# Attention with recurrent state: the rms factors are turned by VectorE and written out in four pieces instead of turned by TensorE

## The diff under test

`rms` gets 32 columns, of which 16 are zero. VectorE transposes the 128x32 tile in its four blocks of 32x32, each in place: block i of `turned` holds the 16 factors, in its first 16 partitions, for tokens 32i to 32i+31. Four transfers of 2 KB (16 rows of 128 bytes) put the blocks into `factors`. TensorE's transpose R, its turn in the PJ banks, and ScalarE's copy to `rT` are gone. VectorE's transpose stands behind `pq_stage(g + 1)`, so in the middle of the slot, where R and the copy stood at its end. The wait for the factors in DRAM counts all four transfers; the read into `spread` is as before.

```diff
@@ -29,23 +29,23 @@
     assert D == P and DK == P and T == BANK and H == 2 * HB and NT == 4
     SCALE = 1.0 / float(np.sqrt(DK))
     NR = 2 * H
+    BLK = 32
 
 
 
     def slot_jobs(g):
         s, j = divmod(g, NT)
         a = [("A", g + 2, k) for k in range(4)] if g + 2 < NG else []
-        r = [("R", g + 2)] if g + 2 < NG else []
         b = [("B", g + 1, i) for i in range(2)] if g + 1 < NG else []
         p = [("P", s + 1, h) for h in range(H)] if s + 1 < NSEQ else []
         if j == 2:
-            return a + b + p[:HB] + r
+            return a + b + p[:HB]
         if j == 3:
-            return a + p[HB:HB + 2] + b + p[HB + 2:] + r
-        return a + b + r
+            return a + p[HB:HB + 2] + b + p[HB + 2:]
+        return a + b
 
     order = [("A", g, k) for g in range(2) for k in range(4)]
-    order += [("R", 0), ("R", 1)] + [("P", 0, h) for h in range(H)] + [("B", 0, 0), ("B", 0, 1)]
+    order += [("P", 0, h) for h in range(H)] + [("B", 0, 0), ("B", 0, 1)]
     for g in range(NG):
         order += slot_jobs(g)
     job = {key: n for n, key in enumerate(order)}
@@ -124,8 +124,8 @@
         squared = wqk_in
         ssq = pair("ssq", [P, NR])
         ln_ms = sb("ln_ms", [P, NR])
-        rms = [sb(f"rms{i}", [P, NR]) for i in range(4)]
-        rT = pair("rT", [NR, P])
+        rms = [sb(f"rms{i}", [P, BLK]) for i in range(4)]
+        turned = pair("turned", [P, BLK])
         spread = pair("spread", [P, NR, P])
         vp = pair("vp", [P, HW])
         v_scale = sb("v_scale", [P, H])
@@ -252,6 +253,7 @@
 
         SPLIT_JOBS = (1, 2, 3, 4, 5, 6, 9, 10)
         SETUP = [BK[0][:, :], BK[1][:, :], SC[:, 0:BANK], SC[:, BANK:2 * BANK]]
+        FACTORS = 16 * P // BLK
         NSMALL = 16 * 8
 
         def split_dst(n, hi):
@@ -282,10 +284,13 @@
             sp.dma_start(xs[1][:, :, :], x[1].rearrange("(j p) d -> p j d", p=P)).then_inc(x_in[1], 16)
 
             def spread_stage(g):
-                sp.wait_ge(proj_read, job["R", g] + 1)
-                sp.dma_start(factors[g].rearrange("(r t) -> r t", r=NR), rT[g % 2][:, :]).then_inc(factors_out, 16)
+                sp.wait_ge(turned_ready, g + 1)
+                rows = factors[g].rearrange("(r t) -> r t", r=NR)
+                for i in range(P // BLK):
+                    sp.dma_start(rows[:, i * BLK:(i + 1) * BLK], turned[g % 2][i * BLK:i * BLK + NR, :])\
+                        .then_inc(factors_out, 16)
                 need(sp, lin_ready, g - 1)
-                sp.wait_ge(factors_out, 16 * (g + 1))
+                sp.wait_ge(factors_out, FACTORS * (g + 1))
                 sp.dma_start(spread[g % 2][:, :, :].rearrange("p r t -> p (r t)"),
                              factors[g].partition_broadcast(P)).then_inc(spread_in, 16)
 
@@ -355,12 +360,6 @@
                     products(pb, [(a_hi[:, cols], xT_hi[par][:, :]),
                                   (a_hi[:, cols], xT_lo[par][:, :]),
                                   (a_lo[:, cols], xT_hi[par][:, :])])
-
-            def R(g):
-                if g < NG:
-                    pb = begin(("R", g))
-                    pe.wait_ge(rms_ready, g + 1)
-                    pe.transpose(pb[0:NR, 0:P], rms[g % 4][:, :], ident[:, :]).then_inc(proj_filled, 1)
 
             def setup_job(n):
                 need(pe, setup_read, n - 3)
@@ -526,10 +525,8 @@
             setup_job(6)
             for k in range(4):
                 A(1, k)
-            R(0)
             pe.wait_ge(wo_loaded, 16)
             setup_job(7)
-            R(1)
             setup_job(8)
             pe.wait_ge(wv_loaded, 16)
             pe.wait_ge(setup_read, 7)
@@ -584,7 +581,6 @@
                     first_factor(s + 1, 2)
                     first_factor(s + 1, 3)
                 increment(g, 1)
-                R(g + 2)
             turn(NG - 1)
             attend(NG - 1)
             assert issued[0] == len(order)
@@ -717,14 +713,7 @@
                     act.activation(ln_ms[:, :], ssq[g % 2][:, :], ACT.Ln, bias=eps[:, 1:2], scale=1.0 / DK)\
                         .then_inc(lnms_done, 1)
                     act.wait_ge(lnms_done, g + 1)
-                    act.activation(rms[g % 4][:, :], ln_ms[:, :], ACT.Exp, scale=-0.5).then_inc(rms_ready, 1)
-
-            def rT_stage(g):
-                if g < NG:
-                    n = job["R", g]
-                    act.wait_ge(proj_filled, n + 1)
-                    need(act, factors_out, 16 * (g - 1))
-                    act.activation(rT[g % 2][:, :], PJ[n % 2][0:NR, 0:P], ACT.Copy).then_inc(proj_read, 1)
+                    act.activation(rms[g % 4][:, 0:NR], ln_ms[:, :], ACT.Exp, scale=-0.5).then_inc(rms_ready, 1)
 
             def v_stage(g, i):
                 if g < NG:
@@ -764,8 +753,6 @@
             for k in range(4):
                 squares(1, k)
             rms_stage(1)
-            rT_stage(0)
-            rT_stage(1)
             first_factor(0, 0)
             first_factor(0, 1)
             setup_hi_stage(9)
@@ -830,7 +817,6 @@
                     first_factor(s + 1, HB + 2)
                     first_factor(s + 1, HB + 3)
                     r_abs_stage(s + 1)
-                rT_stage(g + 2)
                 if j == 3:
                     xn_hi_stage(s + 1)
             attT_stage(NG - 1)
@@ -944,6 +930,12 @@
                         dve.tensor_tensor(p_q[g % 2][:, hs, :], p_raw[s % 2][:, hs, j * P:(j + 1) * P],
                                           spread[g % 2][:, hs, :], ALU.mult).then_inc(pq_ready, 1)
 
+            def turn_stage(g):
+                if g < NG:
+                    dve.wait_ge(rms_ready, g + 1)
+                    need(dve, factors_out, FACTORS * (g - 1))
+                    dve.transpose(turned[g % 2][:, :], rms[g % 4][:, :]).then_inc(turned_ready, 1)
+
             def state_update(g, half):
                 s, j = divmod(g, NT)
                 if j == NT - 1:
@@ -959,6 +951,8 @@
 
             dve.memset(eps[:, 0:1], LN_EPS)
             dve.memset(eps[:, 1:2], RMS_EPS).then_inc(small_ready, 1)
+            for b in range(4):
+                dve.memset(rms[b][:, NR:BLK], 0.0)
             for b in range(2):
                 dve.memset(xT[b][:, 0:1], 0.0)
                 dve.memset(q_decay[b][:, :, :, 0], 1.0)
@@ -978,8 +972,14 @@
             z_stage(0)
             setup_stage(3)
             log_gate_stage(0)
-            for n in range(4, 11):
+            for n in range(4, 7):
                 setup_stage(n)
+            turn_stage(0)
+            setup_stage(7)
+            setup_stage(8)
+            turn_stage(1)
+            setup_stage(9)
+            setup_stage(10)
             dve.wait_ge(small_loaded, NSMALL)
             mix_stage(0)
             norm_stats(1)
@@ -1027,6 +1027,7 @@
                 if j == 0 and s > 0:
                     y_stage(s - 1)
                 pq_stage(g + 1)
+                turn_stage(g + 2)
                 if j == 1:
                     ffn_stage(s)
                 if j == 2:
```

More of the change, by code:

```diff
@@ L210, in build @@
         rms_ready = sem("rms_ready")
+        turned_ready = sem("turned_ready")
         pq_ready = sem("pq_ready")
```

## The computation

```python
xn = layernorm(x)                          # x: [16, 512, 128] f32
q = rms_norm(xn @ Wq.T) * qk_gain          # 8 heads of 128, rms over one head
k = rms_norm(xn @ Wk.T)
v = xn @ Wv.T
g = sigmoid(xn @ Wg.T + bg)                # a gate per token and head
# in chunks of 64 tokens, per head
scores = q @ k.T / sqrt(128)               # causal mask
y_in = softmax(scores) @ v
y_cross = q @ state
state = state * exp(sum(log(g))) + k.T @ v
s = (y_in + y_cross) @ Wo.T
gate = silu(ffn(xn))                       # ffn: sigmoid(xr Wr) * (relu(xk Wk)^2 Wv)
out = x + s * gate
```

## Where the time went without the edit

| | before |
|---|---|
| time, median of 3 (lowest to highest) | 965.64 us (964.54 to 968.22) |
| the profiled execution: its own time, its span | 966.98 us, 965.2 us |
| TensorE busy | 920.4 us, 95% |
| ScalarE busy | 776.0 us, 80% |
| VectorE busy | 727.7 us, 75% |
| GpSimd busy | 617.7 us, 64% |
| chain that ended last | PE 79%, DVE 11%, ACT 6% |
| granted TensorE clock, mean | 0.994 |
| L363, transpose of rms on TensorE | x64, 17.5 us busy, 274 ns each |
| L727, copy to rT on ScalarE | x64, 16.6 us busy, 260 ns each; idle before it 30.1 us, until L363 |
| L1023, reciprocal 128x8 on VectorE | 0.20 us each |
| L944, p_q on VectorE, 128x512 | x128, median 684 ns |
| factors<-rT | x64, 8 KB, issue 0.32 us, landing 1.3 us after it |
| spread<-factors | x64, 1024 KB, landing 4.7 us after the issue |

### One profiled run, no edit

How to read it: one execution, slowest core, us unless ns; L and a number is a source line. 1 busy time by engine, 2 the same in 40 slices (tenths; PEclk the granted TensorE clock), 3 DMA queues, 4 the chain that set the end, 5 groups by cost and what they waited for, 6 DMA issues and landing times.

```text
span 965.2 us, 18030 instructions
## 1 busy us (share of the span) xinstructions
PE 920.4 (95%) x5852; PEld 786.9 (82%) x5852; DVE 727.7 (75%) x1175; ACT 776.0 (80%) x3161; POOL 617.7 (64%) x505
## 2 busy tenths in 40 slices
PE   6889999999999999999999999999999999999996
PEld 5678788888878888788888878888887988878885
DVE  3578686878868688686868868688786869868596
ACT  5778878788788878878788788878878888888762
POOL 0266593847758485593848758485684848669383
PEclk9989999999999999999999999999999999999999
DMA  4212212313212231312313222231312313222230
GB/s 117 100 67 89 96 71 99 111 45 121 89 67 100 87 100 67 98 70 99 111 44 122 89 73 95 96 102 57 122 59 86 110 46 110 89 67 89 89 111 12
DMA packets 40989, 83.69 MB, mean 87 GB/s; under 512 B 3512, under 2 KB 32576, under 8 KB 32704
## 3 DMA queue, kind: packets, MB, share of 16 engines
q1 hardware_dynamic: 40896, 82.53, 24.2%
HBM read 77.80 MB, written 4.72 MB: 85 GB/s over the span
## 4 chain that ended last, share of the span: by engine, by line
PE 79%; DVE 11%; ACT 6%; issue 1%; POOL 1%; SPq 1%; DMA 0%; POOLq 0%; DVEq 0%
PE PJ L329 34%; PE SC L445 11%; PE OUT L473 8%; PE OUT L485 8%; PE BK L459 4%; ACT wqk_in L710 3%; DVE own L1004 3%; PE BK L499 2%; PE BK L500 2%; PE BK L501 2%; DVE own L998 2%; DVE own L995 2%; DVE top L1002 2%; DVE own L994 2%; PE MI L436 1%; PE MI L423 1%
## 5 line engine op out<-in xcount | busy, mean ns | idle before, releaser
L710 ACT ACTIVATE wqk_in<-PJ 128x128 f32<-128x128 f32 x1008 | 263.5, 283 | 32.1 <-PE PJ L329 32.0
L1122 POOL TENSOR_TENSOR att<-own,inv_total 64x512 f32<-64x512 f32 x64 | 122.3, 1910 | 163.4 <-DVE inv_total L1023 142.7
L710 ACT ACTIVATION_READ_ACCUMULATOR wqk_in<-PJ 128x1 f32 x1008 | 216.4, 216 | 0.0
L329 PE MATMUL PJ<-w_hi,xT_hi 128*128 128x512 f32 x384 | 172.8, 450 | 22.8 <-ACT wqk_in L710 22.2
L1095 POOL TENSOR_TENSOR v_lo<-wv_in,v_hi 128x512 fp32r<-128x512 f32 x96 | 148.6, 1571 | 51.4 <-ACT v_hi L636 51.4
L944 DVE TENSOR_TENSOR p_q<-p_raw,spread 128x512 f32<-128x512 f32 x128 | 121.7, 980 | 70.8 <-ACT p_raw L701 68.3
L329 PE MATMUL PJ<-w_lo,xT_hi 128*128 128x512 f32 x384 | 152.4, 397 | 0.0
L329 PE MATMUL PJ<-w_hi,xT_lo 128*128 128x512 f32 x384 | 152.2, 396 | 0.0
L445 PEld LDWEIGHTS SC<-xT,p_q 128*128 128x128 f32 x1024 | 124.1, 192 | 13.5 <-issue 7.7
L473 PEld LDWEIGHTS OUT<-vp,attT 128*128 128x128 f32 x1024 | 125.5, 194 | 6.9 <-issue 1.6
L473 PE MATMUL OUT<-vp,attT 128*128 128x128 f32 x1024 | 126.4, 277 | 0.9 <-ACT attT L741 0.9
(11 more groups left out here) (135 smaller groups left out, 1909.7 us busy)
## 6 DMA issues: line engine op xcount, KB each, us to landing
spread<-factors SPq DMA_DIRECT2D x64, 1024.0 KB, 4.7
xs<-in_x SPq DMA_DIRECT2D x16, 256.0 KB, 5.3
y<-in_x SPq DMA_DIRECT2D x16, 256.0 KB, 2.8
out<-y SPq DMA_DIRECT2D x16, 256.0 KB, 2.3
factors<-rT SPq DMA_DIRECT2D x64, 8.0 KB, 1.3
wqk_in<-in_Wq SPq DMA_DIRECT2D x1, 512.0 KB, 4.6
wqk_in<-in_Wk SPq DMA_DIRECT2D x1, 512.0 KB, 5.7
wo_in<-in_Wo SPq DMA_DIRECT2D x1, 512.0 KB, 4.8
```

The lines of the kernel that those rows point to most:

```text
L329: last = pe.matmul(pb[:, :], lhsT, rhs, start=(i == 0), stop=(i == len(hi_lo_pairs) - 1))
L710: last = act.activation(junk[:, i, :], PJ[n % 2][:, i * D:(i + 1) * D], ACT.Square, accum_out=ssq[g % 2][:, k * HB + i:k * HB + i + 1])
L1122: pool.tensor_tensor(att[b][CH:P, :, CH:P], own[b][CH:P, :, :], over(inv_total[b][:, :], CH)[CH:P, :, :], ALU.mult).then_inc(att_b_ready, 1)
```

## Expected

TensorE was taken to bound the kernel, busy 920 of 965 us. Transposes (7 us) and bank waits (6.9 us) made 14 us; less about a third, 965.6 - 9.6 = 956 us, range 948 to 963.

## Measured

Faster: a run takes 1.1% less time than it did.

The changed kernel takes 956.01 us (954.03 to 959.09, 4 runs) where the kernel before takes 966.75 us (964.54 to 968.22, 4 runs): a ratio of 0.9894, 95% interval 0.9859 to 0.9928. Against the 19 runs of the kernel before that were made beside the experiments (median 966.29) the gain is 10.3 us; the interval of the ratio allows 7 to 13.6 us.

What follows compares the result with a forecast made beforehand.

Steps and rivals of the forecast that it cites:

- 14 us taken off TensorE's path: End of each tile on TensorE: 7 us of transposes and 6.9 us of waits for ScalarE's copy can go, together 14 us.
- a third for waits that come back: About a third of the 14 us is taken off, since TensorE's waits on ScalarE elsewhere take back part of the gain.
- 0.11 us for a transpose: Between TensorE's matmuls at a tile's end: each rms transpose costs 0.03 + 0.08 = 0.11 us, over 64 tiles 7 us.
- the second 7 of them: Two PJ banks: the transpose's turn makes the second projection behind it wait for ScalarE's copy, 6.9 us in 15 waits.
- ScalarE's relief: ScalarE loses 64 copies, 16.6 us, mostly in time it waited for TensorE; helps only where projections wait for it.
- VectorE's transposes estimated at 0.1 to 0.2 us: VectorE gets 64 small transposes, 0.1 to 0.2 us each, mostly absorbed in its 83.6 us of waits for the scores.
- about 1 us of delay within the slack: Three more issues of 0.32 us delay the factors about 1 us; one product shifts about 0.2 us, other tiles have slack.
- the way to about 975 us: Short writes land 2 us later, one tile in four waits, 15 waits of 1.3 us; chance of slower by over 0.5%: 0.06.

## Review

### Why the prediction was right, and where its sum was made up otherwise

The prediction was 956 us (range 948 to 963), from 14 us taken off TensorE's path less a third for waits that come back. Measured: 956.0 us. The mechanism was right. That the number came out to the tenth is luck: the third was taken without a row that gives it, a term was left out that made up for it, and the interval of the gain is 7 to 13.6 us.

**The main cause: TensorE no longer does the transpose between its projections, and the transpose no longer takes a turn in the two PSUM banks.** With the 64 transposes alone put back, without a turn in the banks, the kernel took 962.4 us instead of 956.0; with transposes, turns and copies put back beside the new way, 966.2 us, the time of before (966.3). With the copies on ScalarE alone put back it took 958.1 us. Of the 10.3 us, 6.4 are TensorE's transposes by these medians. The other 3.9 us divide less surely, since the changed kernel's own executions spread over 5 us: 2.0 for ScalarE's copies, and 1.9 that come only when the banks' turn is there as well.

**0.11 us for a transpose, read from starts and not from its 0.27 us record: right.** Over 14 sequences the starts of TensorE's matmuls move up at the ends of the four tiles by 0.11, 0.11, 0.26 and 0.40 us, 0.88 us per sequence and 14 us in all. This is seen in the traces before and after. The 0.11 us is in each; the further 0.15 us at tile j = 2 is the turn in the banks (the next projection had waited for the copy of the projection just before the transpose, and now waits for the one before that), and the further 0.29 us at j = 3 is the wait for rT, which stood on ScalarE behind another operation. So the predicted 14 us were there, but the second 7 of them by another sum. The prediction took the 6.9 us that the weight loads stood waiting for the copy. In starts of matmuls this wait is worth 0.29 us a sequence, 4.6 us; the other 2.4 us are the bank's turn at j = 2, which the prediction did not have.

**"A third comes back through waits of TensorE on ScalarE": right in kind and near in size (5.3 us for 4.4), and it is one place.** The time from tile j = 0 to the next, counted from `own`, VectorE's first operation on the scores of a tile, grew by 0.23 us although its transpose is gone. Counted from the same point a sequence before, TensorE's scores bring this tile's `own` 0.58 us earlier. ScalarE works without a pause from the last projections of a sequence on, and its v_hi starts only 0.34 us earlier: 0.2 us because its input is, and 0.15 us because the copy is gone. Behind v_hi (ScalarE copies the scaled v as fp32r, its high part) follows v_lo (GpSimd takes the rest), then VectorE's subtraction of the maximum from the scores, then the exponentials on ScalarE, then the squares that free the bank for TensorE's second v projection. The timeline of one such tile, before:

```profile
393.83 0.68 DVE L994 TENSOR_TENSOR own<-SC,spread 64x512 f32<-64x512 f32 x1 [3.15 <-PE SC L445]
...
396.11 2.99 POOL L1095 TENSOR_TENSOR v_lo<-wv_in,v_hi 128x512 fp32r<-128x512 f32 x2 [0.89 <-ACT v_hi L636]
...
396.70 1.25 DVE L1004 TENSOR_TENSOR own<-own,top 128x512 f32<-128x512 f32 x1
...
397.98 0.63 ACT L806 ACTIVATE own<-own 128x512 f32<-128x512 f32 x1 [0.43 <-DVE own L1004]
...
399.70 0.50 PE L329 MATMUL PJ<-w_hi,xT_hi 128*128 128x512 f32 x1 [1.13 <-ACT wqk_in L710]
```

and after:

```profile
386.67 0.68 DVE L994 TENSOR_TENSOR own<-SC,spread 64x512 f32<-64x512 f32 x1 [2.62 <-PE SC L444]
...
389.28 2.99 POOL L1096 TENSOR_TENSOR v_lo<-wv_in,v_hi 128x512 fp32r<-128x512 f32 x2 [0.98 <-ACT v_hi L632]
...
389.60 1.52 DVE L1004 TENSOR_TENSOR own<-own,top 128x512 f32<-128x512 f32 x1
...
391.15 0.63 ACT L793 ACTIVATE own<-own 128x512 f32<-128x512 f32 x1 [0.40 <-DVE own L1004]
...
392.87 0.50 PE L334 MATMUL PJ<-w_hi,xT_hi 128*128 128x512 f32 x1 [1.08 <-ACT wqk_in L706]
```

From the first `own` to v_lo it is 2.28 us before and 2.61 after, to the exponentials 4.15 and 4.48, and to TensorE's held-up projection 5.87 and 6.20: the same 0.33 us each time. Of it 0.24 us is v_hi's later start, and 0.09 us is that its record ends later, which the last section shows. VectorE's subtraction starts no later against v_lo, it starts earlier, and ends 1.84 us after the start of v_lo in both (397.95 - 396.11, and 391.12 - 389.28). So it does in all six traces, with v_lo starting anywhere from 2.27 to 2.71 us after `own`. It takes 1.25 and 1.52 us where the same operation takes 0.69 us in other tiles, so its end goes with v_lo's start. The Trainium skill, page "SBUF — State Buffer", section "SBUF: two separate sides", says that a VectorE operation with two inputs in SBUF and a GpSimd operation that reads SBUF exclude each other for a whole instruction. The constant 1.84 us behind v_lo agrees with that rule, though no run here took v_lo away. With xn_hi (the same copy for the normalised input), 0.6 us of ScalarE's work, moved out of this unbroken stretch into an earlier pause, the same tile reads:

```profile
384.64 0.68 DVE L994 TENSOR_TENSOR own<-SC,spread 64x512 f32<-64x512 f32 x1 [2.63 <-PE SC L444]
...
386.94 2.99 POOL L1096 TENSOR_TENSOR v_lo<-wv_in,v_hi 128x512 fp32r<-128x512 f32 x2 [5.71 <-ACT v_hi L632]
...
387.51 1.26 DVE L1004 TENSOR_TENSOR own<-own,top 128x512 f32<-128x512 f32 x1
...
390.52 0.50 PE L334 MATMUL PJ<-w_hi,xT_hi 128*128 128x512 f32 x1 [1.11 <-ACT wqk_in L706]
```

The subtraction is back at 1.26 us, the projection at 5.88 us behind `own`, the tile at 12.32 us (12.41 before, and 12.63 after the change), and the kernel at 951.1 us, 4.9 us faster than with the change. So 16 times 0.33 us, 5.3 us, is what the chain of ScalarE, GpSimd and VectorE kept of TensorE's 14 us. That this chain's start on ScalarE sets it is shown by this run; how v_lo holds up the subtraction rests on the timelines. VectorE's transposes don't make the loss: with TensorE's transposes, their turns and the copies beside them the tile took 12.41 us. TensorE waited at this place before the change too (1.13 us), and what the move of xn_hi would bring there is open.

**ScalarE's relief, thought to be hidden in pauses but for the places where projections wait for it: right.** 16.6 us of copies went, and with copies of 18.8 us put back the kernel took 958.1 us, 2.0 more. The trace shows as much in tile j = 0, behind ScalarE's unbroken stretch (12.63 to 12.73 us, 1.6 us in 16 sequences), and in the setup (0.4 us).

**VectorE's transposes estimated at 0.1 to 0.2 us and absorbed: right.** They take 0.198 us each, 12.7 us, never waited for `rms`, and VectorE's wait for the scores fell by 19.5 us. With the old way beside them the kernel took no longer than before (966.2 us against 966.3). The Trainium skill, page "VectorE: DVE Perf Modes", section "The three transpose paths", says that VectorE can only turn blocks of 32x32; the change lives with that because the four transfers put the blocks together. This kernel agrees: it needs its four blocks turned each in place.

**The transfers, thought to cost about 1 us of delay within the slack: right for the usual landing.** The spread transfer behind the store of y starts 0.9 us later (median of 14 sequences) and its product follows 4.9 us behind it instead of 5.5. The short writes land in 1.4 us against 1.3 for the single one, so the way to about 975 us, by writes that land 2 us late, did not arise. What the prediction did not weigh is that a spread transfer lands anywhere from 4.2 to 7.8 us after its issue. In the profile after, VectorE waited for it 8 times, up to 1.8 us, and no tile was longer for it; with the old way beside the new one four waits of 2.3 to 2.8 us cost about 1.1 us each. The Trainium skill, page "DMA: Bandwidth & Descriptors", section "Specifications", gives 512 bytes as the least transfer for the full rate. That is a rule for the rate, which no run here measures; the landing of these small writes, with rows of 128 bytes where they had 512, came 0.1 us later.

**What the sum left out: the setup, 1.6 us.** The second transpose of the setup waited for factors that were not ready, with weight transposes and projections standing behind it on TensorE. Before:

```profile
27.64 0.28 PE L363 MATMUL PJ<-ident,rms 128*16 128x128 f32 x1 [0.20 <-ACT wqk_in L710]
27.76 0.62 PE L384 MATMUL SC<-ident,wo_in 128*128 128x128 f32 x4
29.35 0.27 PE L363 MATMUL PJ<-ident,rms 128*16 128x128 f32 x1 [0.98 <-ACT rms L720]
29.46 0.60 PE L384 MATMUL BK<-ident,wo_in 128*128 128x128 f32 x4
29.82 0.48 PE L329 MATMUL PJ<-xT_hi,a_hi 128*128 128x512 f32 x1
```

After:

```profile
27.46 0.60 PE L383 MATMUL SC<-ident,wo_in 128*128 128x128 f32 x4
27.89 0.60 PE L383 MATMUL BK<-ident,wo_in 128*128 128x128 f32 x4
28.25 0.48 PE L334 MATMUL PJ<-xT_hi,a_hi 128*128 128x512 f32 x1
```

The first projection behind them starts 1.57 us earlier, and so does the first tile (first `own` at 42.66 instead of 44.23 us). With the transposes alone put back the first `own` came at 44.59 us, with the copies alone put back at 43.04 us. The forecast took 14 - 4.4 = 9.6 us; the account is 14 from the tiles' ends, less 5.3 in tile j = 0, plus 1.6 in the setup, about 10.3 us, against 10.3 measured. The loss was a little larger than predicted and the forgotten setup covered it. The agreement to a tenth says less than it seems to: the account leaves out the first tile and the last stretch, where the clock differs from run to run.

### What to carry to other kernels

Price a small operation in a dense engine by how far it pushes the start of the next one (0.11 us here, where its record says 0.27), and add what its turn in a shared pair of buffers makes the next jobs wait; the work that the other engine loses may be worth next to nothing (16.6 us of copies gave about 2). After taking time off the busiest engine, look for the tile that gets longer: there another chain sets the pace, and it shows what to move next (0.6 us of ScalarE's work moved into a pause gave 4.9 us). Look at the setup by itself: one engine waiting there for a value that it only passes on was paid in full (1.6 us). Hold the slack of a transfer against its longest landing and not against the median one: the same 1 MB read took 4.2 to 7.8 us here.

### What the runs showed that was not expected

ScalarE's records grow within an unbroken stretch while its pace stays. In the timeline after, in tile j = 0:

```profile
384.50 0.27 ACT L706 ACTIVATE wqk_in<-PJ 128x128 f32<-128x128 f32 x1
...
384.75 0.28 ACT L706 ACTIVATE wqk_in<-PJ 128x128 f32<-128x128 f32 x1
...
390.04 0.37 ACT L706 ACTIVATE wqk_in<-PJ 128x128 f32<-128x128 f32 x1
...
390.29 0.38 ACT L706 ACTIVATE wqk_in<-PJ 128x128 f32<-128x128 f32 x1
```

The squares start every 0.25 us throughout, but their durations rise from 0.27 to 0.38 us; before the change they were 0.25 us at this place. Their mean rose from 283 to 295 ns although nothing about them changed. The ends do matter a little: v_lo starts 0.08 us behind the end of v_hi in both traces, and this end is only 0.25 us earlier than before where v_hi's start is 0.34 us earlier. The growth at this place goes with the missing copy. In the three traces in which ScalarE does its 16x128 copy before this stretch (before the change, copies put back alone, old way beside the new) the squares stay at 0.25 us there and v_hi at 0.61 us; in the three without it they grow, and v_hi takes 0.70 us. So with the copies put back v_hi started 0.19 us later against `own`, but v_lo only 0.10 us, which is what the tile lost. Why a small copy keeps the records short is not shown.
